# Another order of the opening work in an attention and LoRA-expert layer: what each engine does, and when, before its first softmax step

## The diff under test

The warm-up has 22 matmuls for 9. The queue of loads takes the last piece of x and the first half of the tables ahead of the first query weights. The high casts of the six weight pieces that GpSimd splits in the opening move to ScalarE; GpSimd keeps the subtractions. The value projection `project_v(2)` comes before the scores of step 0, `project(4)` after the first two of them; `project_v(3)` uses bank `ps_m` in place of `ps_o` and waits for `v_low(2)`. VectorE takes the first masks ahead of `rotated(3)` and `qk_low(3)`, and `qk_low(4)`, `rotated(5)` and `qk_low(5)` move into step 0. `times_v` waits for each pair of value tiles as it needs them, not for all four. Functions named above that the diff does not show are in the listing of the kernel.

```diff
@@ -30,7 +30,7 @@
 EPS = 1e-5
 MASKED = -3.0e38
 STAGE = 1024
-WARM_UP = 9
+WARM_UP = 22
 BANK = 512
 
 
@@ -126,7 +126,7 @@
                     (("wv", 0, 0), slice(0, C // 2)), (("wv", 0, 0), slice(C // 2, C))]
     split_first = [w for w, _ in FIRST_SPLITS]
     split_on_pool = [w for w in split_order if w not in split_first]
-    high_on_act = [w for w in sum(step_splits, []) if w[:2] != ("wq", G)]
+    high_on_act = [w for w in split_on_pool if w[:2] != ("wq", G)]
     high_on_pool = [w for w in split_on_pool if w not in high_on_act]
 
     ctx = ExitStack()
@@ -273,7 +273,7 @@
             return startup_bank(r) if r < 6 else ps_m[:]
 
         def value_bank(u):
-            return (free_bank[1], free_bank[3], ps_m[:], ps_o[:])[u] if u < 4 else ps_m[:]
+            return (free_bank[1], free_bank[3], ps_m[:], ps_m[:])[u] if u < 4 else ps_m[:]
 
 
         PARTS = ((slice(0, E),), (slice(0, E // 2), slice(E // 2, E)))
@@ -345,9 +345,9 @@
             sp.dma_start(stage[1][:, 0:C * D], wv[0][:, 0:C * D]).then_inc(v_chunks_in, 16)
             sp.dma_start(stage[1][:, C * D:], wv[0][:, C * D:]).then_inc(stage_in[1], 16)
             load_x(4)
-            load(2)
             load_x(5)
             load_tables(0)
+            load(2)
             load(3)
             load_tables(1)
 
@@ -383,15 +383,8 @@
                 if (kind, n, half) in high_on_act:
                     pool.wait_ge(w_high, high_on_act.index((kind, n, half)) + 1)
                 else:
-                    if kind == "wk" and n:
-                        pool.wait_ge(proj_ready, rope_at[("k", n - 1, 1)] + 1)
-                    if kind == "wv" and n:
-                        pool.wait_ge(v_proj, 4 * n)
-                    if kind == "wq" and n:
-                        pool.wait_ge(proj_ready, rope_at[("q", n - 1, half)] + 1)
-                    pool.wait_ge(*loaded((kind, n, half)))
-                    if kind == "wq" and n == G:
-                        pool.wait_ge(base_summed, half + 1)
+                    pool.wait_ge(proj_ready, rope_at[("q", n - 1, half)] + 1)
+                    pool.wait_ge(base_summed, half + 1)
                     nc.gpsimd.tensor_scalar(hi, src, 1.0, 1.0, ALU.mult, ALU.mult).then_inc(w_hi_done, 1)
                     pool.wait_ge(w_hi_done, high_on_pool.index((kind, n, half)) + 1)
                 a = lo.shape[1] // 2
@@ -466,7 +459,6 @@
             nc.gpsimd.tensor_scalar(ident_r[:], ident[:], 1.0, 1.0, ALU.mult, ALU.mult).then_inc(built, 1)
             split(*split_order[2])
             split(*split_order[3])
-            split(*split_order[4])
 
             pool.wait_ge(edges_in, 16)
             pool.wait_ge(warmed, 1)
@@ -475,6 +467,7 @@
                     first = (i * 2 + e) * P
                     nc.gpsimd.tensor_scalar(mask[:, i, at:at + P], p[:, 0, 0, first:first + P], 1.0, 1.0,
                                             ALU.mult, ALU.mult).then_inc(built, 1)
+            split(*split_order[4])
             split(*split_order[5])
             for h in range(H):
                 norm(0, h)
@@ -489,7 +482,7 @@
                 if before is not None and step_value(s - 1) is not None:
                     rotated(before)
                     qk_low(before)
-                if todo and not is_light(s):
+                if s and todo and not is_light(s):
                     split(*todo.pop(0))
                 if more:
                     norm(s + 1, 0)
@@ -602,10 +595,10 @@
 
             def times_v(s, t):
                 k, j, n = turned_until(s) + t, KEYS_FROM[s % I] + t, s // I
+                if s % 4 == 0 and (t == 0 or j % 2 == 0):
+
+                    pe.wait_ge(v_split, 4 * (s // 4) + j // 2 + 1)
                 if t == 0:
-                    if s % 4 == 0:
-
-                        pe.wait_ge(v_split, 4 * (s // 4 + 1))
                     if s == STEPS - 1:
 
                         pe.wait_ge(masked, STEPS * H)
@@ -732,15 +725,15 @@
             project(1)
             project(2)
             project(3)
-            project(4)
+            pe.wait_ge(rope_sin, 1)
+            project_v(2)
             scores(0, 0)
             scores(0, 1)
-            project(5)
+            project(4)
             scores(0, 2)
             scores(0, 3)
-            pe.wait_ge(rope_sin, 1)
-            project_v(2)
-            pe.wait_ge(rope_sin, 2)
+            project(5)
+            pe.wait_ge(v_split, 3)
             project_v(3)
             pe.wait_ge(built, IDENT_BUILT)
 
@@ -759,7 +752,7 @@
                     times_wo(s - 1)
                 if s == 0:
 
-                    pe.wait_ge(v_split, 3)
+                    pe.wait_ge(v_split, 4)
                     project(first)
                 times_v(s, 0)
                 turn_p(s, 2)
@@ -880,14 +873,14 @@
                 hi, _, _ = weight(kind, n, half)
                 if kind == "wk":
                     act.wait_ge(proj_ready, rope_at[("k", n - 1, 1)] + 1)
-                elif kind == "wq":
+                elif kind == "wq" and n:
                     act.wait_ge(proj_ready, rope_at[("q", n - 1, half)] + 1)
                 elif kind == "wv":
                     act.wait_ge(v_proj, 4 * n)
-                elif n == G - 1:
+                elif kind == "wo" and n == G - 1:
 
                     act.wait_ge(proj_ready, len(rope_order))
-                elif n:
+                elif kind == "wo" and n:
                     act.wait_ge(wo_ready, 2 * n)
                 act.wait_ge(*loaded((kind, n, half)))
                 nc.scalar.copy(hi, raw_weights((kind, n, half))).then_inc(w_high, 1)
@@ -933,20 +926,24 @@
             x_high(4)
             x_high(5)
             v_high(0)
+            split_high(*split_order[2])
+            v_high(1)
+            split_high(*split_order[3])
             qk_high(0)
-            v_high(1)
             qk_high(1)
+            split_high(*split_order[4])
             qk_high(2)
+            v_high(2)
+            exp(0, 0)
             qk_high(3)
-            exp(0, 0)
             exp(0, 1)
+            split_high(*split_order[5])
+            split_high(*split_order[6])
             exp(0, 2)
             exp(0, 3)
             qk_high(4)
-            v_high(2)
-            qk_high(5)
+
             v_high(3)
-
             for s in range(STEPS):
                 more = s + 1 < STEPS
                 before, first, value, second = step_rope(s - 1, 1), step_rope(s, 0), step_value(s), step_rope(s, 1)
@@ -955,7 +952,10 @@
                 p_high(s, 1)
                 if s:
                     o_high(s - 1)
-                if todo and not is_light(s):
+                else:
+                    split_high(*split_order[7])
+                    qk_high(5)
+                if todo and s and not is_light(s):
                     split_high(*todo.pop(0))
                 if before is not None and step_value(s - 1) is not None:
                     qk_high(before)
@@ -1202,35 +1202,33 @@
             weights_low(3)
             x_low(4)
             x_low(5)
+            v_low(0)
             dve.wait_ge(tables_in[0], 32)
             rope(0)
-            v_low(0)
+            v_low(1)
             qk_low(0)
-            v_low(1)
             dve.wait_ge(tables_in[1], 32)
             rope(1)
             rope(2)
             qk_low(1)
             qk_low(2)
-            rope(3)
+            times_tables(3)
+            v_low(2)
 
             dve.wait_ge(built, BUILT)
             mask_max(0, 0)
+            rotated(3)
+            mask_max(0, 1)
             qk_low(3)
-            mask_max(0, 1)
+            invert(0, 0)
+            invert(0, 1)
+            mask_max(0, 2)
+            mask_max(0, 3)
             times_tables(4)
-            invert(0, 0)
-            mask_max(0, 2)
-            invert(0, 1)
-            mask_max(0, 3)
             invert(0, 2)
+            invert(0, 3)
             rotated(4)
-            invert(0, 3)
             times_tables(5)
-            qk_low(4)
-            rotated(5)
-            v_low(2)
-            qk_low(5)
             v_low(3)
             dve.wait_ge(y_in, 16)
 
@@ -1244,6 +1242,9 @@
                 p_low(s, 0)
                 if s:
                     o_low(s - 1)
+                else:
+                    qk_low(4)
+                    rotated(5)
                 if has_moved(s):
                     turn_blocks(s)
                 if more:
@@ -1253,6 +1254,7 @@
                     mask_max(s + 1, 1)
                     invert(s + 1, 0)
                 if s == 0:
+                    qk_low(5)
                     times_tables(first)
                 if more and s and not is_light(s):
                     add_y(s - 1)
```

## What the kernel has to compute

```python
def attn(x):
    q = (x @ Wq.T).reshape(B, S, 32, 128).transpose(0, 2, 1, 3)
    k = (x @ Wk.T).reshape(B, S, 8, 128).transpose(0, 2, 1, 3)
    v = (x @ Wv.T).reshape(B, S, 8, 128).transpose(0, 2, 1, 3)
    q = q * cos + rotate_half(q) * sin
    k = k * cos + rotate_half(k) * sin
    k, v = jnp.repeat(k, 4, axis=1), jnp.repeat(v, 4, axis=1)
    scores = jnp.einsum('bhqd,bhkd->bhqk', q, k) / jnp.sqrt(128)
    scores = jnp.where((jnp.abs(i - j) < 128)[None, None], -jnp.inf, scores)
    out = jnp.einsum('bhqk,bhkd->bhqd', softmax(scores), v)
    return out.transpose(0, 2, 1, 3).reshape(B, S, 4096) @ Wo.T

def ffn(x):
    base = x @ W_base.T + b_base
    weights = sparsemax(x @ W_router.T + b_router)
    h = jnp.einsum('bsd,edr->bser', x, lora_A)
    return base + jnp.einsum('bser,bse,ero->bso', h, weights, lora_B)

x = layernorm(x + attn(x))          # x: 2 x 1024 x 512
x = layernorm(x + ffn(x))
```

## Where the time went without the edit

| what | value |
|---|---|
| median of 3 runs | 429.39 us (428.69 to 429.82) |
| the profiled execution, its own time | 429.96 us |
| its span, slowest core (the 8 cores: 422.8 to 428.2) | 428.2 us |
| PE (TensorE) busy | 409.7 us, 96% |
| DVE (VectorE) busy | 284.3 us, 66% |
| POOL (GpSimd) busy | 274.8 us, 64% |
| ACT (ScalarE) busy | 210.0 us, 49% |
| chain that ended last | PE 87%, DVE 4%, DMA 3%, issue 2%, ACT 2% |

### One profiled run, no edit

How to read it: one execution, slowest core, us unless ns; L and a number is a source line. 1 busy time by engine, 2 the same in 40 slices (tenths; PEclk the granted TensorE clock), 3 DMA queues, 4 the chain that set the end, 5 groups by cost and what they waited for, 6 DMA issues and landing times.

```text
span 428.2 us, 6541 instructions; the slowest of 8 cores (422.8 to 428.2 us)
## 1 busy us (share of the span) xinstructions
PE 409.7 (96%) x2390; PEld 355.2 (83%) x2390; DVE 284.3 (66%) x571; ACT 210.0 (49%) x366; POOL 274.8 (64%) x252
## 2 busy tenths in 40 slices
PE   5986999999999999999999999999999997999995
PEld 2884989888988899888988899888988895787785
DVE  3499896758575775757575765757575755756654
ACT  4212365545464555545463646535563644556421
POOL 1493788856587767756587767757586854557800
PEclk8898999999999999999999999999999999899999
DMA  7952041230422312230423113221323120111001
GB/s 187 325 136 90 2 119 55 67 83 12 99 69 33 110 26 98 69 80 13 113 57 90 54 22 106 65 78 18 107 61 87 51 98 0 51 50 51 0 2 49
DMA packets 35296, 30.85 MB, mean 72 GB/s; under 512 B 26688, under 2 KB 27200, under 8 KB 35264
## 3 DMA queue, kind: packets, MB, share of 16 engines
q1 hardware_dynamic: 35264, 30.43, 26.0%
HBM read 27.01 MB, written 0.52 MB: 64 GB/s over the span
## 4 chain that ended last, share of the span: by engine, by line
PE 87%; DVE 4%; DMA 3%; issue 2%; ACT 2%; POOL 0%; SPq 0%; DVEq 0%; ACTq 0%
PE ps_t L599 10%; PE ps_m L525 9%; PE ps_m L527 9%; PE ps_m L526 9%; PE ps_s L525 7%; PE ps_s L527 6%; PE ps_s L526 6%; PE ps_o L623 6%; PE ps_o L620 6%; PE ps_o L621 6%; DMA p<-in_xT 3%; PE ps_m L638 3%; PE ps_m L639 3%; PE ps_m L643 3%; DVE rope_s L1047 1%
## 5 line engine op out<-in xcount | busy, mean ns | idle before, releaser
L856 ACT CAST pT_hi<-ps_t 128x512 fp32r<-128x512 f32 x101 | 57.2, 584 | 102.3 <-PE ps_t L599 102.3
L432 POOL TENSOR_SCALAR p<-p,row_inv 128x896 f32<-128x896 f32 x64 | 65.6, 1029 | 60.8 <-DVE row_inv L1092 60.8
L1097 DVE TENSOR_TENSOR pT_lo<-ps_t,pT_hi 128x512 fp32r<-128x512 f32 x101 | 69.6, 689 | 23.8 <-ACT pT_hi L856 23.2
L850 ACT ACTIVATE p<-p,neg_max 128x896 f32<-128x896 f32 x64 | 67.0, 1047 | 32.6 <-DVE neg_max L1087 32.5
L1084 DVE CUSTOM_DVE_ANT_0 p<-ps_s,mask 128x896 f32<-128x896 f32 x64 | 68.9, 1077 | 4.1 <-PE ps_s L527 4.1
L599 PEld LDWEIGHTS ps_t<-ident,p 128*128 128x128 f32 x404 | 49.5, 141 | 11.4 <-POOL p L432 0.3
L599 PE MATMUL ps_t<-ident,p 128*128 128x128 f32 x404 | 58.4, 274 | 0.0
L525 PE MATMUL ps_s<-k_hi,q_hi 128*128 128x512 f32 (+1 forms) x128 | 50.6, 395 | 3.9 <-DVE q_lo L1070 3.3
L527 PE MATMUL ps_s<-k_hi,q_lo 128*128 128x512 f32 (+1 forms) x128 | 47.9, 374 | 0.0
L526 PE MATMUL ps_s<-k_lo,q_hi 128*128 128x512 f32 (+1 forms) x128 | 47.7, 373 | 0.0
L620 PE MATMUL ps_o<-pT_hi,v_hi 128*128 128x512 f32 x94 | 40.2, 428 | 2.2 <-DVE oT_lo L1108 2.2
(11 more groups left out here) (266 smaller groups left out, 1024.0 us busy)
## 6 DMA issues: line engine op xcount, KB each, us to landing
stage<-in_wq SPq DMA_DIRECT2D x18, 512.0 KB, 4.0
stage<-in_wo SPq DMA_DIRECT2D x16, 512.0 KB, 4.6
p_moved<-p_blocks SPq DMA_DIRECT2D x176, 16.0 KB, 1.8
stage<-in_wk SPq DMA_DIRECT2D x8, 256.0 KB, 4.2
stage<-in_wv SPq DMA_DIRECT2D x4, 512.0 KB, 4.5
p<-in_xT SPq DMA_DIRECT2D x4, 256.0 KB, 6.0
p<-in_xT SPq DMA_DIRECT2D x2, 512.0 KB, 9.8
stage<-in_wv SPq DMA_DIRECT2D x2, 256.0 KB, 7.0
```

Of the source, the lines that this page charges most:

```text
L432: nc.gpsimd.tensor_scalar(p[:, s % 2, h, :], p[:, s % 2, h, :], row_inv[:, s % 2, h:h + 1], 1.0, ALU.mult, ALU.mult).then_inc(normed, 1)
L850: nc.scalar.activation(p[:, s % 2, h, :], p[:, s % 2, h, :], ACT.Exp, bias=neg_max[:, s % 2, h:h + 1], scale=SCALE, accum_out=row_sum[:, s ...
L856: nc.scalar.copy(pT_hi[:, k % 2, :], ps_t[:, k % 2, :]).then_inc(pT_hi_done, 1)
L1097: nc.vector.tensor_tensor(pT_lo[:, k % 2, :], ps_t[:, k % 2, :], pT_hi[:, k % 2, :].bitcast(F32), ALU.subtract).then_inc(pT_split, 1)
```

## Forecast, written ahead of the run

TensorE was taken as the limit from step 0 on, but not in the opening, where VectorE's chain waits for x. First masks some 3.5 us sooner, less later weights, gave 429.4 - 4.5 = 424.9 us, between 421.5 and 428.0.

## Measured

Change in run time: -0.32%.

The changed kernel takes 427.81 us, the median of 20 runs (lowest 426.77); the kernel before took 429.15 us beside it. The ratio is 0.9968, interval 0.9960 to 0.9975: 1.4 us faster, where 4.5 us were forecast. A few executions of either kernel fell into a slower state of the chip and are left out of every ratio.

What follows compares the result with a forecast made beforehand.

Steps and rivals of the forecast that it cites:

- what the opening saves should reach the end nearly whole: From step 0 on: TensorE is the limit, busy 96% of the span, so the opening's saving reaches the end nearly whole.
- project_v(2) leaves the stretch ahead of the first transposes: Opening, TensorE: project_v(2) fills idle time and leaves the stretch before the first transposes; no separate size given.
- The forecast of 47.5 us for the first transposes: End of the opening: first transposes, at 52.02 us before, come at about 47.5 us.
- the 4.5 us of the sum: Whole kernel: the opening's net gain taken off the time, 429.4 - 4.5 = 424.9 us.
- The loads: Opening's load queue: last piece of x, no longer behind 512 KB of query weights, lands 1.3 us sooner.
- The warm-up: First projection: longer warm-up bridges the wait for x, giving 2.4 GHz; about 2 us on TensorE, partly lost again.
- The casts and VectorE: Opening, VectorE: two subtractions overlapped by GpSimd fall from 1.74 to near 0.69 us each, 2 us together.
- The later query weights: Opening, counted against the change: query weights land later, GpSimd's first subtraction ends perhaps 1 us later.
- The strongest rival named: Opening: warm-up outlasts x by over 2 us, ScalarE's casts block; ends 2 us later, 431.4 us; slower by over 0.3%: 0.06.

## Looking back

### Why the prediction had the direction and missed the size

The main cause, from the runs: the order of the loads makes the kernel faster, and the rest of the change takes half of that back. With the last piece of x and the first tables ahead of the first query weights, and nothing else changed, the kernel took 426.37 us beside 429.32 us, a ratio of 0.9936 (0.9921 to 0.9950). The whole change has 0.9968 (0.9960 to 0.9975). All that is in it beside the loads thus costs 0.3%, 1.4 us, once the loads are right. The profiles agree: with the loads alone the first transposes came at 46.7 us and step 1 ended at 94.2 us in the mean of the cores, with the whole change at 47.1 and 95.8 us. Without the new loads the rest brings little by itself: the changed kernel with the old loads had 0.9984 (0.9964 to 1.0004). The parts overlap.

**The step that failed: "what the opening saves should reach the end nearly whole".** In the mean of the 8 cores the first transposes came 2.9 us sooner (50.0 to 47.1 us), but step 0 ended only 2.3 us sooner and step 1 only 1.4 us sooner, which is what the runs measured at the end. The change pushes work of the opening into steps 0 and 1, and the prediction priced that work nowhere. It has two parts:
- GpSimd and ScalarE do step 0's first weight split a slot later. The output weights, which follow it through the stage buffers, are then split too late for step 1. With that split put back in its old slot alone, step 1 took 23.7 us for 24.6 us and the ratio was 0.9936 (0.9913 to 0.9959).
- VectorE has three pieces of opening work inside step 0, and TensorE waits 0.8 us for the low part of a transposed p (pT_lo) behind them. With one of them, 0.67 us long, also moved behind that pT_lo, the wait was 0.2 us and the stretch from the first transposes to the end of step 0 took 23.5 us for 24.1 us. This part is shown by the profile alone. With both repairs the ratio was 0.9930 (0.9907 to 0.9954), no different from one repair or from the loads alone.

**A term that brought nothing: "project_v(2) leaves the stretch ahead of the first transposes".** The first masks were to come 3.5 us sooner and the first transposes 4.5 us. In the mean both came 2.9 us sooner: the stretch between them took 12.7 us before and after. The value projection left it, but `project(4)`, moved from ahead of the first scores to behind them, entered it, and that was not counted. With the loads alone, where that order stays as it was, the stretch took 11.6 us. So the changed kernel had its first masks 0.7 us sooner than the kernel with the loads alone, and its first transposes 0.4 us later. Some 0.5 us of that longer stretch is a stop of TensorE right ahead of the transposes, on all 8 cores, which the kernel with the loads alone does not have.

**A second error of size: one core was taken for all.** The forecast of 47.5 us for the first transposes was good for the core it was worked out on: 51.85 us before, 47.69 us after. But that was the core with the latest opening of the kernel before; the 8 cores stood between 45.8 and 51.9 us. In the mean the gain was 2.9 us, not the 4.5 us of the sum. Nor did all cores have the loss to win back: the two subtractions of VectorE that GpSimd slows down (k_lo and q_lo, the low parts of a key and a query projection) were both slow on 5 cores, one of them on 2, and neither on one.

**The loads: right, but sized too small.** The forecast was 1.3 us, for 512 KB less in front of the last piece of x. The last piece of x was split 2.5 us sooner. With only the old order of loads put back into the changed kernel it was 2.3 us later again and the first transposes 0.9 us later (ratio 0.9984, with an interval that overlaps the changed kernel's); with the new loads alone in the old kernel the first transposes came 3.3 us sooner. The same piece had been slowed before by GpSimd, which started on the query weights beside it (the subtraction took 2.04 us, after 1.23 us on that core), and with the loads alone TensorE's wait of 2.7 to 3.5 us for VectorE's q_lo, which 7 of the 8 cores had, was gone on all of them, with the clock at 1.00 between 35 and 40 us where those 7 had 0.50 to 0.80. One transfer moved, and losses that had been booked as separate went with it. What this wait, the slow subtractions ahead of it and the clock behind it cost is seen within the kernel before: its one core without them had its first transposes 3.2 us ahead of a core whose last piece of x was split at the same time. On the order of loads, the Trainium skill, DMA: Bandwidth & Descriptors, section Queues, rings and completion order, says that each DMA engine consumes the descriptors of one queue in ring order. By that rule bytes put ahead of x delay x, and the traces agree: on one core the last piece of x is cast at 17.96 and 18.14 us in the two kernels with the weights first, and at 15.34 and 15.47 us in two with x first.

**The warm-up: right on the clock, wrong on the end.** About 2 us were forecast for the first projection at 2.4 GHz, partly lost again. The clock rose as forecast (0.59 to 1.00 granted between 10 and 15 us). With 9 warm-up matmuls for 22 in the changed kernel the ratio was 0.9967, the same. TensorE gained time there and then waited for the late query weights, 2.4 us on one core for 0.5 us with the short warm-up.

**The casts and VectorE: right in the row, wrong as a sum.** VectorE's two subtractions, k_lo and q_lo, were to fall from 1.74 to 0.69 us each once GpSimd casts nothing beside them, and did. A part of the slowing only moved: on the same core the rotary sum of the first key projection takes 1.51 us where it took 0.69. With the casts put back on GpSimd in the changed kernel they took 1.23 and 1.52 us, the first transposes came 1.3 us later, and the ratio was 1.0049 (1.0029 to 1.0069), so in the new order of the engines the move of the casts is needed. But the new loads alone, with the casts on GpSimd, already brought them to 1.23 and 0.77 us on the same core, since GpSimd's work came at another time. The two gains overlap and must not be added. The Trainium skill, SBUF — State Buffer, section Who interferes with whom, says that a VectorE instruction with two inputs in SBUF contends with a GpSimd instruction that reads SBUF, and one with at most one such input, outside its 2-port modes, does not. The traces agree: the subtraction from rope_a, both inputs in SBUF, takes 0.69 or 1.74 us; the products out of PSUM take 0.68 us beside a busy GpSimd too.

**The later query weights: named, and too small.** The forecast was 1 us later. It was 0.9 us on that core and 2.5 us in the mean (20.3 to 22.8 us), and the new order of loads is not its only cause: with the old one in the changed kernel it was 22.6 us, as ScalarE casts these weights behind x. It gave a new wait of up to 2.5 us. On the 5 cores where TensorE waited 1.9 to 2.5 us the clock behind it fell to 0.68 to 0.91 and the first masks came 11.8 us behind the weights; on the two cores that waited at most 0.5 us it stayed at 1.00 and they came 10.9 us behind. So I estimate the fall at 0.9 us on 5 of 8 cores. With the loads alone the weights were later still (23.4 us), but 7 of the 8 cores kept the full clock and the kernel gained 2.7 us. Late weights by themselves thus did not take the gain back; no run removed this wait from the changed kernel.

The strongest rival named, a slower kernel because the warm-up outlasts x and ScalarE's casts block its queue, did not happen: the first projection started 0.65 us later in the mean (7.65 to 8.30 us), and this was caught up. ScalarE's first key cast started at 22.05 us on core 6, where it had been 23.95 us.

### What to carry to other kernels

Work pushed out of an opening has to be priced where it lands: look for the first wait in the steps behind it, through the shared buffers too, before an earlier start is counted as time. Do not add the gains of parts that feed one chain; try the cheapest part alone first, here one line in the order of loads, which was worth more than the whole. Size a change from the mean of the cores as well as from the slowest, because the slowest of one profile is partly chance.

### What the hardware showed that was not expected

The clock can fall on some cores and not on others in the same work. Late in every kernel TensorE waits 2.2 us for one oT_lo, the low part of a step's output, on every core. Windows of the kernel after, core 2:

```profile
355.00:360.00 5.00, 2.82 (x14) 2.23 (x13) 2.17 (x4) 2.08 (x4) 3.79 (x4) 0.99 0.00 0
360.00:365.00 5.00, 5.00 (x21) 4.13 (x21) 4.37 (x11) 2.86 (x5) 2.27 (x3) 0.67 0.33 108
```

and core 3:

```profile
355.00:360.00 5.00, 4.03 (x21) 3.13 (x21) 2.58 (x5) 1.73 (x3) 2.57 (x3) 1.00 0.00 0
360.00:365.00 5.00, 3.12 (x16) 2.67 (x17) 4.48 (x11) 2.87 (x7) 3.48 (x4) 1.00 0.12 20
```

Core 2 drops to 1.2 GHz for part of the second window and takes 17.4 us for the next step; core 3 keeps 2.4 GHz and takes 15.9 us. In the profiled executions 7 of 8 cores paid this 1.5 us in the kernel before, 2 in the kernel after, 3 to 6 in the others. One execution each cannot tell whether a kernel has an influence on it; no run here removed that wait, so it stays open. In the two profiles compared above it makes about 1 us of the 2.3 us by which the mean span of the cores fell (426.2 to 423.9 us); the other 1.4 us are there at the end of step 1. So two profiles can differ by over 1 us in span with no difference in their work.
